# A mixture of experts in a vision tower: variance and powers on GpSimd, rescaling spread over the experts, two fetches ahead of the first scatter

**Profile.** One profiled execution on the slowest core, in us unless ns is written; L12 is line 12 of the kernel. 1 busy time (PEld: TensorE's weight loads), 2 busy tenths in 40 slices (PEclk: granted clock), 3 DMA queues, 4 the chain that ended last, 5 costly groups with the idle time before them and its releaser, 6 DMA issues. The chain is left out here.

```text
span 1578.2 us, 30453 instructions
## 1 busy us (share of the span) xinstructions
PE 1386.9 (88%) x9020; PEld 1196.2 (76%) x9020; DVE 1039.9 (66%) x3999; ACT 885.2 (56%) x2030; POOL 527.0 (33%) x558
## 2 busy tenths in 40 slices
PE   2799989989984888788888869997999999999998
PEld 2698889888984566555666547775999999999997
DVE  0566665667565887879877577422777777777776
ACT  2467766657653476776667769511444444444443
POOL 0111220222122155333552410002556555655563
PEclk9999999989876899999999989997999999999999
DMA  5303321331014514331332244573111111111110
GB/s 170 140 1 144 129 73 70 135 115 41 21 42 117 175 47 115 94 98 40 113 94 62 62 121 124 153 240 122 32 46 34 41 45 44 36 40 45 45 35 15
DMA packets 171402, 130.68 MB, mean 83 GB/s; under 512 B 10325, under 2 KB 166276, under 8 KB 168628
## 3 DMA queue, kind: packets, MB, share of 16 engines
q1 hardware_dynamic: 171316, 129.70, 27.3%
HBM read 96.87 MB, written 32.81 MB: 82 GB/s over the span
## 5 line engine op out<-in xcount | busy, mean ns | idle before, releaser
L1833 PE MATMUL ps_f<-f_xnT_parts,l_wide 128*128 128x384 f32 x891 | 180.1, 346 | 1.6 <-DVE f_h L2059 1.6
L1821 POOL TENSOR_TENSOR f_lexp<-f_consts,f_lsub 128x24 f32<-128x24 f32 x33 | 137.8, 4177 | 90.2 <-DVE f_lsub L2009 90.2
L1833 PEld LDWEIGHTS ps_f<-f_xnT_parts,l_wide 128*128 128x128 f32 x891 | 151.3, 188 | 1.8 <-issue 1.8
L1050 POOL TENSOR_TENSOR expert_rows_parts<-expert_rows,expert_rows_parts 98x512 fp32r<-98x512 f32 x64 | 82.1, 1284 | 199.5 <-ACT expert_rows_parts L1228 199.5
L433 PE MATMUL ps_tokens<-pixelsT,patch_wT 112*128 112x224 f32 (+1 forms) x560 | 137.7, 400 | 10.0 <-ACT pixelsT L565 6.1
L433 PEld LDWEIGHTS ps_tokens<-pixelsT,patch_wT 112*128 112x128 f32 (+1 forms) x560 | 117.5, 217 | 15.5 <-ACT pixelsT L565 7.8
L1919 ACT ACTIVATE f_gate<-ps_f 128x384 f32<-128x384 f32 x132 | 65.0, 492 | 104.3 <-PE ps_f L1833 103.2
L1093 PE MATMUL ps_e_ring<-expert_hidden,e_w 128*128 128x392 f32 x256 | 102.4, 530 | 21.4 <-ACT expert_hidden L1210 20.9
L386 POOL TENSOR_TENSOR ln_var_eps<-ln_meanvar,ln_eps 99x4 f32<-99x4 f32 x64 | 13.3, 208 | 299.9 <-DVE ln_meanvar L721 298.8
L1843 PE MATMUL ps_f<-l_down,f_hidden 128*128 128x128 f32 x792 | 110.2, 283 | 0.0
L1110 PE MATMUL ps_e_ring<-expert_rows_parts,onehot 98*99 98x256 f32 x512 | 75.2, 293 | 33.0 <-ACT expert_rows L1223 14.9
(11 more groups left out here) (211 smaller groups left out, 3547.3 us busy)
## 6 DMA issues: line engine op xcount, KB each, us to landing
pixels<-in_x SPq DMA_DIRECT2D x24, 1200.5 KB
toeplitz<-scratch_apad SPq DMA_DIRECT2D x128, 153.1 KB
wanted_tokens<-scratch_slots SPq DMA_DIRECT2D x16, 606.4 KB
scratch_h<-front_rows SPq DMA_DIRECT2D x8, 792.0 KB
scratch_xn<-xn SPq DMA_DIRECT2D x8, 792.0 KB
xn_rows<-scratch_xn SPq DMA_DIRECT2D x8, 792.0 KB
h_rows<-scratch_h SPq DMA_DIRECT2D x8, 792.0 KB
front_rows<-scratch_xs SPq DMA_DIRECT2D x16, 396.0 KB
```

The costliest lines, as they stand in the source:

```text
L1050: nc.gpsimd.tensor_tensor(vp[:, b % 2, :, 1, :], vr_[:, b % 2, :, :], vp[:, b % 2, :, 0, :].bitcast(F32), ALU.subtract).then_inc(vlr, 1)
L1821: nc.gpsimd.tensor_tensor(lexp[:, :, :].rearrange("p j e -> p (j e)"), cons[:, 2, :], lsub[:, :, :].rearrange("p j e -> p (j e)"), ALU.pow ...
L1833: x = nc.tensor.matmul(psum(s)[:, 0:COL], w["wide"][:, a, c], xnp[:, b, :], start=p == 0, stop=p == 2)
```

**Old kernel.**

| what | us |
|---|---|
| time before, median of 3 (range) | 1575.24 (1574.97 to 1579.73) |
| the profiled execution: its time, its span | 1580.28, 1578.2 |
| busy over the span: PE, DVE, ACT, POOL | 1386.9, 1039.9, 885.2, 527.0 |
| start of the first phase of groups 1, 2, 3, 4 | 573.6, 621.7, 672.9, 720.9 |
| first gathers of the second phase in groups 1, 2, 3 | 598.8, 650.0, 698.1 |
| usual: PE, four matmuls of one layer of an expert | 1.48 |
| usual: ACT, two GELUs of one expert; one bias | 1.05; 0.59 |

**Computes.**

```python
# h: (64, 197, 128); 8 experts, each takes its 49 best tokens of an image
h = h + _L0_ffn_ref(_layernorm(h), Wg, W1, b1, W2, b2)
h = h + _L1_attn_ref(_layernorm(h), ...)      # begins with _srms

def _L0_ffn_ref(x, Wg, W1, b1, W2, b2):
    S = softmax(x @ Wg, axis=-1)
    G, I = top_k(swapaxes(S, 1, 2), 49)
    ex = take_along_axis(x[:, None], I[..., None], axis=2)
    hmid = gelu(einsum('bekh,ehf->bekf', ex, W1) + b1, approximate=False)
    out = einsum('bekf,efh->bekh', hmid, W2) + b2
    return zeros_like(x).at[arange(b)[:, None, None], I].add(G[..., None] * out)

def _layernorm(x): return (x - mean(x)) / sqrt(var(x) + 1e-5)
def _srms(x):      return x / (sqrt(mean(x * x)) + 1e-08)
```

**Patch.** The addition of eps and the copy of the variance leave DVE; GpSimd adds eps and takes the two powers as two operations. Rescaling, four operations after each of experts 2 to 5, becomes single operations: one before and two after the bias from expert 3 on, the sixteenth behind the last bias. The gathers 2 and 3 come ahead of the rows 2 and the first scatter, and each later gather one place earlier. On DVE, the coefficients stand behind two instead of four sets of one-hots in groups 0, 2 and 4, and normalising stands behind all one-hots and the token picking.

```diff
-        base = l.sb("e_pow_base", [TP, 4, 2, 4])
-        root = l.sb("e_pow_root", [TP, 4, 2, 4])
+        base = l.sb("e_var_eps", [TP, 4, 4])
+        epst = l.sb("e_eps", [TP, 4, 4])
+        root = l.sb("e_pow_root", [TP, 2, 4, 4])
...
-        order = [f"out{e}" for e in range(E0)] + ["fetch0", "fetch1", "rows0", "rows1"]
-        for b in range(GI):
-            order += [f"rows{b + 2}", f"fetch{b + 2}", f"spread{b}"] if b + 2 < GI else [f"spread{b}"]
+        order = [f"out{e}" for e in range(E0)] + ["fetch0", "fetch1", "rows0", "rows1", "fetch2", "fetch3", "rows2", "spread0"]
+        for b in range(1, GI):
+            order += ([f"rows{b + 2}"] if b + 2 < GI else []) + ([f"fetch{b + 3}"] if b + 3 < GI else []) + [f"spread{b}"]
...
-                    pool.wait_ge(prer, 4 * g + a + n)
+                    pool.wait_ge(varr, 4 * g + a + n)
                     k = slice(a, a + n)
-                    nc.gpsimd.tensor_tensor(root[:, k, :, :], base[:, k, :, :], pw[:, k, :, :], ALU.pow).then_inc(scr, n)
+                    nc.gpsimd.tensor_tensor(base[:, k, :], mv[:, k, :, 1], epst[:, k, :], ALU.add).then_inc(baser, n)
+                    nc.gpsimd.tensor_tensor(root[:, 1, k, :], mv[:, k, :, 1], pw[:, 1, k, :], ALU.pow)
+                    pool.wait_ge(baser, 4 * g + a + n)
+                    nc.gpsimd.tensor_tensor(root[:, 0, k, :], base[:, k, :], pw[:, 0, k, :], ALU.pow).then_inc(scr, n)
...
                     to_rows(g, 0)
                     to_rows(g, 1)
+                    if more:
+                        fetch(g, 2)
+                        fetch(g, 3)
                     for b in range(GI):
                         if b + 2 < GI:
                             to_rows(g, b + 2)
-                            if more:
-                                fetch(g, b + 2)
+                        if more and 0 < b < GI - 3:
+                            fetch(g, b + 3)
                         spread(g, b)
...
+                        if later and e >= 3:
+                            rescale(g - 1, 1 - par, 3 * e - 9)
                         if e:
                             biased(g, e - 1)
-                        if later and 2 <= e < 6:
-                            rescale(g - 1, 1 - par, e - 2)
+                        if later and e >= 3:
+                            rescale(g - 1, 1 - par, 3 * e - 8)
+                            rescale(g - 1, 1 - par, 3 * e - 7)
                     biased(g, E0 - 1)
+                    if later:
+                        rescale(g - 1, 1 - par, 15)
...
-                    v.wait_ge(dv, step(x))
-                    nc.vector.tensor_scalar(base[:, k, 0, :], mv[:, k, :, 1], EPS, None, ALU.add)
-                    nc.vector.tensor_copy(base[:, k, 1, :], mv[:, k, :, 1]).then_inc(prer, 1)
+                    x.then_inc(varr, 1)
...
-                    for e in range(4):
+                    ahead = 2 if part is not None else 4
+                    for e in range(ahead):
                         onehots(e)
                     if more:
                         select(g + 1, 0)
                         select(g + 1, 1)
                     if g:
                         coefficients(g - 1, 0, 4)
-                    for e in range(4, E0):
+                    for e in range(ahead, E0):
                         onehots(e)
-                        if part is not None and e == E0 - 1:
-                            part_slots(part)
-                        if more:
+                        if more and e >= 4:
                             select(g + 1, e - 2)
-                        if g and e >= 5:
-                            normalise(g - 1, e - 5)
-                    if more:
-                        select(g + 1, 6)
-                    if g:
-                        normalise(g - 1, 3)
-                    if more:
-                        select(g + 1, 7)
-                    if more:
-                        fetched(g, 0)
-                        fetched(g, 1)
+                    if part is not None:
+                        part_slots(part)
+                    for k in range(3):
+                        if g:
+                            normalise(g - 1, k)
+                        if more and k < 2:
+                            select(g + 1, k + 6)
+                    if more:
+                        for b in range(4):
+                            fetched(g, b)
+                            if g and b == 1:
+                                normalise(g - 1, 3)
+                    elif g:
+                        normalise(g - 1, 3)
                     v.wait_ge(hin[g % 2], 16 * (g // 2) + 16)
                     for b in range(GI):
-                        if more and b + 2 < GI:
-                            fetched(g, b + 2)
+                        if more and 0 < b < GI - 3:
+                            fetched(g, b + 3)
                         added(g, b)
```

More of the change, by code:

```diff
@@ L924, in experts @@
         scale = l.sb("e_scale", [TP, 4, 4])
-        pw = l.sb("e_powers", [TP, 4, 2, 4])
+        pw = l.sb("e_powers", [TP, 2, 4, 4])
         ring = [l.ps(f"ps_e_ring{i}", [D, 512]) for i in range(4)]
@@ L936, in experts @@
         outd = vx["stored"]
-        prer, cfr = l.sem("e_base_ready"), l.sem("e_coefs_ready")
-        order = [f"out{e}" for e in range(E0)] + ["fetch0", "fetch1", "rows0", "rows1"]
-        for b in range(GI):
-            order += [f"rows{b + 2}", f"fetch{b + 2}", f"spread{b}"] if b + 2 < GI else [f"spread{b}"]
+        varr, baser, cfr = l.sem("e_var_ready"), l.sem("e_base_ready"), l.sem("e_coefs_ready")
+        order = [f"out{e}" for e in range(E0)] + ["fetch0", "fetch1", "rows0", "rows1", "fetch2", "fetch3", "rows2", "spread0"]
+        for b in range(1, GI):
+            order += ([f"rows{b + 2}"] if b + 2 < GI else []) + ([f"fetch{b + 3}"] if b + 3 < GI else []) + [f"spread{b}"]
         NU = len(order)
@@ L1060, in _ @@
                 for i, p in enumerate((-0.5, 0.5)):
-                    nc.gpsimd.memset(pw[:, :, i, :], p).then_inc(cst, 1)
-                pool.wait_ge(cst, 4)
+                    nc.gpsimd.memset(pw[:, i, :, :], p).then_inc(cst, 1)
+                nc.gpsimd.memset(epst[:, :, :], EPS).then_inc(cst, 1)
+                pool.wait_ge(cst, 5)
                 for k in range(4):
@@ L1188, in _, with rescale @@
                 act.sem_inc(eor, GI)
-                def rescale(g, par, k):
-                    act.wait_ge(cfr, 4 * g + k + 1)
-                    if k == 0 and not (isinstance(g, int) and g == 0):
+                def rescale(g, par, i):
+                    k, q = i // 4, i % 4
+                    if q == 0:
+                        act.wait_ge(cfr, 4 * g + k + 1)
+                    if i == 0 and not (isinstance(g, int) and g == 0):
                         act.wait_ge(outd, 32 * g)
-                    for q in range(4):
-                        x = nc.scalar.activation(xs[:, 2 * k + q // 2, q % 2, :], hb[:, par, 2 * k + q // 2, q % 2, :], ACT.Identity, bias=shift[:, 1, k, q:q + 1], scale=scale[:, k, q:q + 1])
-                    x.then_inc(xsr, 1)
+                    x = nc.scalar.activation(xs[:, 2 * k + q // 2, q % 2, :], hb[:, par, 2 * k + q // 2, q % 2, :], ACT.Identity, bias=shift[:, 1, k, q:q + 1], scale=scale[:, k, q:q + 1])
+                    if q == 3:
+                        x.then_inc(xsr, 1)
                 def biased(g, e):
@@ L1240, in _ @@
                     body(g, g % 2, g + 2 < NG)
-                for k in range(4):
-                    rescale(NG - 1, (NG - 1) % 2, k)
+                for i in range(16):
+                    rescale(NG - 1, (NG - 1) % 2, i)
             @block.vector
             def _(v):
-                v.wait_ge(cst, 4)
+                v.wait_ge(cst, 5)
                 nc.vector.tensor_copy(tok[:, :], toki[:, :]).then_inc(tokr, 1)
@@ L1307, in stats @@
                         x = nc.vector.bn_aggr(mv[:, k, q, :], st[:, k, q, :])
-                    v.wait_ge(dv, step(x))
-                    nc.vector.tensor_scalar(base[:, k, 0, :], mv[:, k, :, 1], EPS, None, ALU.add)
-                    nc.vector.tensor_copy(base[:, k, 1, :], mv[:, k, :, 1]).then_inc(prer, 1)
+                    x.then_inc(varr, 1)
                 def coefficients(g, a, n):
                     k = slice(a, a + n)
-                    rstd, mean = root[:, k, 0, :], mv[:, k, :, 0]
+                    rstd, mean = root[:, 0, k, :], mv[:, k, :, 0]
                     v.wait_ge(scr, 4 * g + a + n)
-                    x = step(nc.vector.tensor_tensor(rms[:, 0, k, :], rstd, root[:, k, 1, :], ALU.mult))
+                    x = step(nc.vector.tensor_tensor(rms[:, 0, k, :], rstd, root[:, 1, k, :], ALU.mult))
                     nc.vector.tensor_scalar(grow[:, k, :], rstd, 1.0, None, ALU.add)
```

**Estimate beforehand.** TensorE should set the expert stage's pace, but ScalarE holds it once per group; ScalarE's conversions bound the rest of the scatter phase. Savings of 23 and 8 us, 31, less about 1, gave 1545 us, 8 times in 10 within 1531 to 1561.

**After the run.** Faster: a run takes 1.3% less time than it did.

| what | before | after |
|---|---|---|
| median us (range), runs | 1575.11 (1572.11 to 1579.73), 4 | 1554.07 (1551.29 to 1560.85), 4 |
| ratio after to before, 95% interval | | 0.987 (0.9828 to 0.9912) |
| profiled execution: its time, its span | 1580.28, 1578.2 | 1551.86, 1550.1 |
| the eight groups, first hidden layer to last scatter | 383.1 | 362.4 |
| expert phases of the eight groups, sum | 203.2 | 179.8 |

The kernel became 21 us faster, 1545 us had been forecast. The expert phase of a group is counted from its first hidden layer to its first gather, the scatter phase from there to the next group's first hidden layer, both read from the starts of TensorE's matmuls.

The account below looks back on a forecast made before the run.

Parts of the forecast that it names:

- small powers at the end: At the kernel's end: more small powers were to cost about 1 us, taken off the 31 us.
- first half: Expert phase: coefficients come as the first rescaling is reached, TensorE is no longer held; 23 us saved.
- second half: Scatter phase: DVE stops holding TensorE and early fetches fill part of the waits; 8 us counted.
- the hold of TensorE in the expert phase: Expert phase: ScalarE awaits coefficients, delaying the GELU and TensorE; some 4 us in an odd, 7 us in an even group.
- The sum of 23 us: Expert phases, net of hidden layers: 2.7 us in five groups and about 5 in two.
- A ScalarE slower than TensorE: Expert phase: three rescalings of 0.41 us per expert from the fourth on give back about 1.5 us a group.
- the two powers to take as long as the one: GpSimd, expert phase: two halves of about 2.8 us and a short addition, against 5.50 us for one power.
- about 5 in two where DVE is full: Expert phase of two groups with a full DVE: each was to save about 5 us, net of hidden layers.
- DVE no longer holds TensorE: Scatter phase: DVE's holds of TensorE, 6.8 us, were to go; half was counted.
- Eight us: Scatter phase: half of both savings, DVE's holds and early fetches, as ScalarE's conversions bound the rest.
- what the early gathers fill: Scatter phase: early fetches fill about 1 us of each wait before the first scatter, within 14.9 us.
- The way to be slower: GpSimd: a power costs 5.50 us whatever its size, coefficients come 5 us later, near 1587 us; chance of slower 0.04.

**Why the prediction was right on the whole and too high on the gain.**

The kernel handles its images in eight groups, each with an expert phase (up to the first gather) and a scatter phase; in groups 2 and 4 DVE also picks tokens. The forecast was 30 us less (31 us, less 1 for small powers at the end), of which 21 came. Its first half, on the expert phase, had the main cause right, and that its sum fits is partly luck; its second half, on the scatter phase, failed in two of the eight groups. Counted with a margin of 2%, the ratio of 0.987 (0.983 to 0.991) is "the same", to which 0.05 was given and 0.91 to "faster"; by such a margin the forecast time, 1.9% below before, is no faster either, so the chances did not fit it.

**Main cause of the gain: the hold of TensorE in the expert phase.** The forecast was that ScalarE, waiting for the coefficients ahead of its first rescaling, held the next GELU and with it TensorE, by 4 us in an odd group and 7 us in an even one with its slow matmuls, and that 23 us of this would go. The expert phases became 23.4 us shorter in sum, and TensorE's wait for the GELU went from 20.9 to 3.5 us. With the rescaling alone put back to four operations after each of experts 2 to 5, the hold was 17.5 us again, the expert phases of groups 1, 3, 5, 6 and 7 went from 22.9 to between 25.3 and 26.2 us, and the kernel took 1562.3 us instead of 1554.1 us. Those five groups lost 11.8 us by it; groups 2 and 4 gained 7.3 us, for the reason told below. In groups 2 and 4 the earlier coefficients help as well: there the expert phase took 28.3 and 28.2 us before, 21.8 and 21.1 us with the change, and 23.6 to 23.7 us with either the rescaling or DVE's order put back alone, so either alone takes most of the hold.

**The sum of 23 us fits by two errors that cancel.** Five groups were to give 2.7 us each, 13.5 us, and gave 9.8; groups 2 and 4 were to give 10 us and gave 13.6. A ScalarE slower than TensorE was to give back 1.5 us a group, but in group 4 TensorE ran its expert phase without any wait for a GELU. In the five others the forecast held the two powers to take as long as the one. The statistics did end about 1 us sooner, but together with the addition the powers took 7.7 us in four of these groups, 6.4 us in the last and 6.0 us in groups 2 and 4, against 5.5 us, so in these groups the coefficients came about 1 us later than before, not sooner, and ScalarE still waited 0.4 to 1.1 us for them. What removed most of the hold there is the new rescaling, which asks an expert later; that it comes as single operations was not tested apart. With the variance and powers put back alone the expert phases of the five groups were 3.6 us shorter in sum, about what they had fallen short by, and the kernel took 1548.7 us; that the whole kernel is faster for it is not clear of the noise.

**The step that failed: "about 5 in two where DVE is full", and with it "DVE no longer holds TensorE" in the scatter phase.** DVE's fullness was seen, but only as a limit on what the expert phase saves. Groups 2 and 4 saved 6.5 and 7.1 us in the expert phase and lost 5.1 and 5.4 us in the scatter phase right behind it. DVE picks tokens there, and the new order puts normalising behind all of that. TensorE, now early, waited 5.65 and 5.94 us until DVE had copied the first gathers out of the banks that it needed next; such waits ahead of a gather made 12.4 us in all, where DVE's holds of 6.8 us were to go. GpSimd's subtractions had begun meanwhile, and a normalising beside them took 3.02 us instead of 1.11 us; behind the wait the granted clock was 0.62. With DVE's order alone put back, the normalising was done before the subtractions, the wait was 1.32 us, the two groups took 44.8 us each instead of 49.7 and 49.4 us, and the kernel 1542.6 us instead of 1554.1 us. With only the copies moved ahead of the normalising the wait moved to DVE's first addition, 5.97 us, and nothing was gained (1556.9 us): three normalisings beside the subtractions then took 8.02 us, where one ahead of them took 1.10 us. How the 4.9 us that group 2 gains by DVE's old order divide between the longer normalising, DVE's wait of 1.1 us for the powers and the clock was not measured apart.

**The scatter phase elsewhere was about right in size, and its two causes are not a sum.** Eight us were counted as half of DVE's holds plus half of what the early gathers fill; the other six groups gave 7.7 us. But with the order of gathers put back alone the scatter phases of groups 1, 3 and 5 stayed at 21.1 us (1553.8 us), with the variance and powers put back alone at 21.0 to 21.5 us, and only with both back did they take 23.9 to 24.7 us (1558.0 us). There either is enough. Group 6 kept its 2 us with both put back, and where they come from is not shown. The 1 us counted for more small powers at the end is not shown either: the last group's scatter phase took 20.7 us before and 21.2 us after, and between 20.0 and 21.2 us in the other kernels with the small powers.

**The way to be slower** was a power that costs the same whatever its size, which would have prolonged every hold. A power of 16 values took 2.91 us in groups 2 and 4, one of 32 took 5.43 to 5.50 us. The addition and two powers did cost more than the one, but 2.2 us at most, and the later rescaling covered most of that.

The Trainium skill's page "SBUF — State Buffer", section "SBUF: two separate sides", says that VectorE and GpSimd share one pair of ports under an exclusive lock: a GpSimd operation, or a VectorE operation of certain kinds (in a two-port mode, or with two inputs in SBUF), holds the pair for the whole instruction and blocks the other. The traces agree in that the same normalising takes 3.02 us beside GpSimd's subtractions and 1.11 us without; no run here shows the lock itself, nor the mode in which the normalising ran.

**What to carry to other kernels.**

When an engine is freed of a wait, look at once for who must keep up with it: here TensorE came 6.5 and 7.1 us earlier in two groups, and as DVE's work, which that wait had hidden, was not done yet, 5.1 and 5.4 us of it were lost again. Work that another engine slows down belongs where that engine is idle: DVE's normalising took 1.1 us ahead of GpSimd's subtractions and 2.2 to 3.0 us beside them, and there it also stood in front of what TensorE awaited. The gains of two remedies for the same wait cannot be added up, a forecast that fits in sum is checked group by group, and a part of a change that looks free is timed by putting it back alone.

**What the runs showed of the hardware that was not expected.**

- One power of 32 values per partition took 5.43 us on GpSimd and one of 16 values 2.91 us in groups 2 and 4. An addition and two powers of 16 values took 6.0 us in groups 2 and 4; 7.7 us in groups 1, 3, 5 and 6, where DVE runs sixteen one-hots and four operations of the next selection back to back at that time; and 6.4 us in group 7, where it runs the one-hots alone. In these five groups DVE's step that waits for the second power comes 2.79 us after the end of DVE's run, be it long or short, and that is nearly the length of a power: the second power ends as if it had begun when DVE paused. What holds it until then is not shown; the single power beside the same run took no longer than elsewhere (5.43 and 5.50 us).
- Four normalising operations of DVE took 1.10 to 1.15 us with GpSimd idle, and 2.2 to 3.0 us beside its subtractions; twelve in a row beside five subtractions took 8.02 and 8.11 us.
- The spans of the two powers overlap in the odd groups: the first is listed with 4.62 us from 566.71, the second starts at 569.65. The Trainium skill's page "Perfetto Trace Analysis", section "GPSIMD Engine Instruction", says that such spans are not to be trusted and that starts are to be compared. The trace agrees with it here, so the times above are taken from the first start to the step that waited for the last.
- After a wait of 5.65 us the granted clock of TensorE was 0.62 in the mean of the next 7.3 us, after one of 1.32 us it was not lowered (1.00 in the next 7.1 us; the same eight gather matmuls took 2.95 and 1.67 us).
